# The guards of the fourth and fifth segment stand one tile later in a masked-softmax kernel on eight cores

## The chip, the cores and the metric

The kernel runs on the 8 cores of one Trainium2 chip. Each core takes 1024 of the 8192 rows and runs the same program; nothing is exchanged between cores. The metric is the device time in microseconds (us) of the slowest core; lower is better.

## The reference

For every row i, attention over 8192 entities, where `adj` says which entities count:

```python
scores = (x @ W @ a1)[:, None] + (ent @ W @ a2)[None, :]
e = where(scores > 0, scores, 0.2 * scores)
e = where(adj > 0, e, -9e15)
h = softmax(e, axis=1) @ ent + x
out = layernorm(x + elu(h))
```

`x` is 8192x64, `adj` is 8192x8192 int32 with few ones beside the diagonal, `ent` is 8192x64.

## The kernel before, in words

A core holds entities on the partitions and its 1024 rows on the free axis. The entities are cut into 65 tiles (0 to 64) of 127, and the tiles into five segments of 2, 10, 12, 17 and 24 (`SEGMENTS`), which begin at tiles 0, 2, 12, 24 and 41. Each segment has a softmax of its own with its own shift, its guard; the segments are joined at the end.

What happens to a tile k:

- GpSimd's DMA queue brings `adj` into `mask` as bf16. All 19 transfers are queued in the first 12 us, and the data come in that order.
- VectorE codes the tile (`find_code`, L768) and takes running maxima over the segment (`find_largest`, L784).
- ScalarE writes a relu into one of three score slots in PSUM (`relu`, L412). TensorE adds the coded mask to the slot (`score`, L577) and, in the first tiles of a segment, the guard's row (L583).
- ScalarE takes the exponential out of the slot (L419). Some tiles (15, 18, 21, 27, 31, 35, 39 and some of the last segment) have no relu: VectorE makes their exponent (`make_expo`, L826), and ScalarE takes the exponential of that (L422).
- TensorE weighs the entities with it (`weigh`, L597) two tiles later, and after each pair of tiles sums it for the denominator (`add_up`, L613).

A guard is made while the segment before is still being computed. VectorE folds the maxima of the new segment (`fold_largest`, L792), TensorE turns them into a score slot (`turn_largest`, L549), VectorE reduces them and makes `beta` in five short steps (`make_guard`, L804 to L812), TensorE spreads `beta` (`spread_beta`, L557), and ScalarE keeps it as a row (`keep_beta_row`, L435). The first score of the new segment waits for that row, and SyncE copies the row into the later tiles' masks (L360).

Every engine runs its own list in order, each step held back by semaphores. One table sets all the lists: `USES`, the order in which the three score slots are handed out. It holds the tiles in order, and among them the turn of a guard (`LARGEST`), its spread (`BETA`), the turning back of the sums of the segment before (`SUMS`) and one sum over the entities. `LEADS` says how many tiles ahead of its segment a guard is turned: for segment s+1 right behind tile `FIRST[s+1] - LEADS[s]`. `BETA` comes `BETA_AT` = 2 tiles later. A relu is issued three places of `USES` ahead (`RELU_AHEAD`). Before, guard 3 (of the segment that begins at tile 24) is turned behind tile 18 and spread behind tile 20; guard 4 (tile 41) is turned behind tile 36 and spread behind tile 38.

VectorE's list has a loop of its own over the tiles. `begin[s]` is the tile at which it makes guard s, and from there it spreads the coding, maxima and fold of the next segment evenly over the tiles until the next `begin`:

```python
begin = [0] + [FIRST[s + 1] - LEADS[s] + 1 for s in range(S - 1)]
for k in range(KT):
    s = max(q for q in range(S) if begin[q] <= k)
    ...
    if k == begin[s] and s > 0:
        make_guard(s)
    if not BY_ACT[k]:
        make_expo(k)
    if s + 1 < S:
        here, there = begin[s], begin[s + 1]
        steps = last_step[s + 1] - last_step[s]
        towards_guard(last_step[s] + -(-(k + 1 - here) * steps // (there - here)))
```

After each segment ScalarE copies its two accumulators out of PSUM (`evict_acc`, L442, and `evict_den`, L449), and TensorE's first weighing of the new segment waits for the first of these.

Of the kernel before, what the change touches and what calls it, by code (L numbers as in the profile page):

```python
# [22 lines left out]
NO_ENTITY = 1.0e30  # L23
SEGMENTS = [2, 10, 12, 17, 24]
ON_ACT = [0.34, 1, 0.67, 0.75, 0.6]
LEADS = [1, 3, 6, 5]
ROW_TILES = [2, 3, 4, 3, 6]
T_TILES = [0, 24]
T_AT = [0, 20]
# [30 lines left out]
def build_program(n_rows, n_entities, n_features):  # L60
# [6 lines left out]
    S = len(SEGMENTS)  # L67
    FIRST = [sum(SEGMENTS[:s]) for s in range(S + 1)]
# [52 lines left out]
    with ExitStack() as ctx:  # L121
# [94 lines left out]
        def scores(slot):  # L216
            return z[:, slot].rearrange("p h n -> p (h n)")
# [78 lines left out]
        USES = [(S8, 0), (LARGEST, 0), (BETA, 0)]  # L296
        BETA_USES = {min(FIRST[s] - LEADS[s - 1] + BETA_AT, FIRST[s] - 1): s for s in range(1, S)}
        for k in range(KT):
            s = SEG[k]
            USES.append((TILE, k))  # L300
            if s + 1 < S and k == FIRST[s + 1] - LEADS[s]:
                USES.append((LARGEST, s + 1))
# [381 lines left out]
        def _(dve):  # L684
# [109 lines left out]
            def make_guard(s):  # L794

                def then(ins):
                    ins.then_inc(guard_step, 1)
                    steps[0] += 1
                    dve.wait_ge(guard_step, s * GUARD_STEPS + steps[0])
                steps = [0]  # L800
                T = t_max[:, s, :]
                slot = USES.index((LARGEST, s)) % Z_SLOTS
                dve.wait_ge(largest_turned, s + 1)
                then(nc.vector.tensor_reduce(T, scores(slot).rearrange("p (b c) -> p b c", b=RB), AX_X, ALU.max))  # L804
                part = T_PART_OF[s]
                nc.vector.tensor_scalar(guard_q[:], T, FLOOR, q_shift[:, part:part + 1], ALU.max, ALU.add).then_inc(guard_step, 1)
                steps[0] += 1
                then(nc.vector.scalar_tensor_tensor(out=guard_a[:], in0=T, scalar=FLOOR, in1=s8_shifted[:, part],
                                                    op0=ALU.max, op1=ALU.add))
                then(nc.vector.scalar_tensor_tensor(out=guard_b[:], in0=guard_q[:], scalar=ALPHA, in1=guard_a[:],  # L810
                                                    op0=ALU.mult, op1=ALU.max))
                nc.vector.tensor_scalar(beta[:, s, :], guard_b[:], -1.0 / STRETCH, None, ALU.mult).then_inc(beta_made, 1)  # L812
                if s + 1 < S and T_PART_OF[s + 1] > T_PART_OF[s]:
                    find_w(T_PART_OF[s + 1])

            def sum_entities():
                dve.wait_ge(ent_summed, 1)
                slot = USES.index((ENT, 0)) % Z_SLOTS
                nc.vector.tensor_reduce(ent_sum[:], z[:, slot, 0, 0:CHUNK * F].rearrange("p (k f) -> p f k", f=F), AX_X, ALU.add
                                        ).then_inc(ent_kept, 1)  # L820

            def make_expo(k):

                dve.wait_ge(z_made, k + 1)
                wait_probs_free(dve, k)
                nc.vector.scalar_tensor_tensor(out=probs_of(k), in0=s8_row[:], scalar=t_neg8[:, k:k + 1],  # L826
                                               in1=scores(Z_OF[k]), op0=ALU.max, op1=ALU.add).then_inc(expo_made, 1)
# [23 lines left out]
            def towards_guard(until):  # L851
                nonlocal taken
                for step, where in steps_to_guard[taken:until]:
                    step(*where)
                taken = max(taken, until)
# [10 lines left out]
            def join_guards():  # L866

                dve.wait_ge(beta_made, S)
                then(nc.vector.tensor_scalar(beta_kept[:], t_max[:], FLOOR / 2, 2 * FAR, ALU.is_lt, ALU.mult))
                then(nc.vector.scalar_tensor_tensor(out=beta_kept[:], in0=beta_kept[:], scalar=-FAR, in1=beta[:],  # L870
                                                    op0=ALU.add, op1=ALU.max))
                then(nc.vector.tensor_reduce(beta_all[:], beta_kept[:].rearrange("p s b -> p b s"), AX_X, ALU.min))
                nc.vector.tensor_tensor(scale[:], beta_all[:].rearrange("p (o b) -> p o b", o=1).broadcast_to([P, S, RB]),
                                        beta_kept[:], ALU.subtract).then_inc(scale_args, 1)
                then(nc.vector.tensor_reduce(t_all[:], t_max[:].rearrange("p s b -> p b s"), AX_X, ALU.max))
                then(nc.vector.tensor_scalar(no_edge[:], t_all[:], FLOOR / 2, None, ALU.is_lt))

                nc.vector.tensor_scalar(x_less, x_sb[:], -1.0, None, ALU.add)
# [34 lines left out]

            towards_guard(last_step[0])
            make_guard(0)
            begin = [0] + [FIRST[s + 1] - LEADS[s] + 1 for s in range(S - 1)]
            for k in range(KT):
                s = max(q for q in range(S) if begin[q] <= k)
                if k == ENT_SUM_AT + 1:
                    sum_entities()  # L920
                if k == begin[s] and s > 0:
                    make_guard(s)
                if not BY_ACT[k]:
                    make_expo(k)
                if s + 1 < S:
                    here, there = begin[s], begin[s + 1]
                    steps = last_step[s + 1] - last_step[s]
                    towards_guard(last_step[s] + -(-(k + 1 - here) * steps // (there - here)))
                if k == FIRST[S - 1] + 1:
                    join_guards()  # L930
                if k >= FIRST[S - 1] + JOIN_AT and joins and (joins[0][0] is not join_no_edge or k > ENT_SUM_AT):
                    step, where = joins.pop(0)
                    step(*where)
# [91 lines left out]
```

## Time and profile before

| | us |
|---|---|
| median of 3 timed runs | 201.76 (201.74 to 201.88) |
| the profiled execution's own time | 200.64 |
| its slowest core, first to last instruction (core 1) | 199.1 |
| other cores | 196.7 to 198.7 |

Busy time on the slowest core: TensorE 151.5 us (76% of the span), ScalarE 136.0 (68%), VectorE 129.9 (65%), GpSimd 32.8 (16%). TensorE ran at full clock until the last slices, in which it has little to do. In the profile, "busy" leaves out waiting; the number in brackets at the end of a row of the timeline is the idle time ahead of it, with the instruction that ended it.

### The profile page before, as it was taken

The page shows a single profiled execution, that of the slowest core. Times are in us where ns is not written, and L with a number is a line of the kernel's source. Part 1 is how long each engine was busy: PE and PEld are TensorE (multiplying, and loading weights), DVE is VectorE, ACT ScalarE, POOL GpSimd, SP SyncE. Part 2 cuts the span into 40 slices and gives each one's busy share as a digit, 9 for nine tenths or more (in the row PEclk, how much of TensorE's full clock was granted, in tenths as well). Part 3 has the DMA queues.
Part 4 walks back from the last instruction along what each step waited for, and adds up shares of the span by engine and source line. Part 5 has one row for each costly group of instructions (what it writes and reads, how often), then busy time and mean ns, then how long its engine had stood idle before and what let it go on. Part 6 is the DMA issues. An engine that isn't in the chain of part 4 may idle for free.

```text
span 199.1 us, 2870 instructions; the slowest of 8 cores (196.7 to 199.1 us)
## 1 busy us (share of the span) xinstructions
PE 151.5 (76%) x785; PEld 39.2 (20%) x785; DVE 129.9 (65%) x255; ACT 136.0 (68%) x144; POOL 32.8 (16%) x51
## 2 busy tenths in 40 slices
PE   1405340289997699969999999899999989999700
PEld 0104100211312122312213212221133212222200
DVE  3296679648997897978948695731224494760494
ACT  2003124278897988767999998779899999994210
POOL 7940000000000000000000000000587733600000
PEclk9999999999999999999999999999999999999975
DMA  4999999999999999999999500000579994990001
GB/s 61 200 168 174 163 173 229 222 175 174 184 165 180 173 164 179 178 177 166 186 169 175 106 0 0 0 2 11 211 194 188 195 199 87 193 208 5 3 0 54
DMA packets 5738, 27.34 MB, mean 137 GB/s; under 512 B 892, under 2 KB 986, under 8 KB 4442
## 3 DMA queue, kind: packets, MB, share of 16 engines
q0 software_dynamic: 4752, 24.38, 68.2%
q1 hardware_dynamic: 826, 2.77, 5.6%
q8 instruction: 7, 0.11, 0.2%
q14 instruction: 9, 0.07, 0.2%
q10 hardware_dynamic: 144, 0.00, 0.0%
HBM read 36.49 MB, written 0.26 MB: 185 GB/s over the span
## 4 chain that ended last, share of the span: by engine, by line
PE 45%; DMA 21%; DVE 18%; issue 10%; ACT 2%; POOL 2%; DVEq 1%; another core or an unknown queue 0%; ACTq 0%; POOLq 0%
DMA mask<-adj 21%; PE acc L597 20%; PE z L577 11%; PE acc_den L613 8%; DVE largest L784 4%; DVE mask L768 3%; POOL mask L383 2%; DVE t_raw L716 2%; DVE largest L712 2%; PE z L583 1%; ACT probs L419 1%; DVE largest L792 1%; PE z L549 1%; PE z L630 1%; PE acc_den L623 1%
## 5 line engine op out<-in xcount | busy, mean ns | idle before, releaser
L412 ACT ACTIVATE z<-s_row,t 128x1024 f32<-128x1024 f32 x48 | 53.5, 1114 | 9.1 <-DVE t_max L804 6.0
L597 PE MATMUL acc<-probs,ent_sb 128*64 128x512 f32 x204 | 54.7, 624 | 0.2 <-ACT probs L422 0.2
L419 ACT ACTIVATE probs<-z,t 128x1024 f32<-128x1024 f32 x39 | 42.9, 1108 | 10.0 <-PE z L577 5.8
L577 PE MATMUL z<-mask,score_weights 128*128 128x512 bf16 x130 | 39.4, 396 | 4.4 <-ACT beta_row L435 3.8
L768 DVE TENSOR_SCALAR mask<-mask,w_col 128x1024 bf16<-128x1024 bf16 x65 | 28.9, 481 | 10.1 <-DMA mask<-adj 9.6
L784 DVE TENSOR_TENSOR largest<-largest,mask 128x2048 bf16<-128x2048 bf16 (+1 forms) x24 | 28.7, 1197 | 0.7 <-DVE mask L768 0.5
L613 PE MATMUL acc_den<-probs,ones 128*1 128x512 f32 x188 | 25.8, 591 | 0.0
L826 DVE SCALAR_TENSOR_TENSOR probs<-s_row,t_neg,z 128x1024 f32<-128x1024 f32 x12 | 15.3, 1278 | 15.0 <-PE z L577 15.0
L390 POOL DMA_DIRECT2D mask<-mask x3 | 1.7, 556 | 129.2 <-ACT mask L419 127.8
L422 ACT ACTIVATE probs<-probs,t_col 128x1024 f32<-128x1024 f32 x12 | 13.7, 1145 | 6.5 <-DVE probs L826 6.5
L577 PEld LDWEIGHTS z<-mask,score_weights 128*128 128x128 bf16 x130 | 8.7, 98 | 42.2 <-issue 40.0
L597 PEld LDWEIGHTS acc<-probs,ent_sb 128*64 128x64 f32 x204 | 10.7, 136 | 22.2 <-issue 22.2
L549 PE MATMUL z<-ident_bf,largest 128*128 128x128 bf16 x40 | 3.8, 254 | 14.3 <-DVE largest L792 14.3
L597 PE MATMUL acc<-mask,ent_sb 128*64 128x512 f32 x56 | 14.4, 612 | 0.1
L826 DVE SCALAR_TENSOR_TENSOR mask<-s_row,t_neg,z 128x1024 f32<-128x1024 f32 x5 | 6.4, 1279 | 11.1 <-PE z L583 8.3
L379 POOL TENSOR_TENSOR largest<-largest,ent_sb 128x320 f32<-128x320 f32 x11 | 12.8, 1163 | 0.0
L464 ACT ACTIVATE s_row<-z 128x1024 f32<-128x1024 f32 x1 | 1.0, 1025 | 14.8 <-PE z L533 14.8
L383 POOL DMA_DIRECT2D mask<-adj x19 | 10.2, 630 | 0.3 <-issue 0.3
L419 ACT ACTIVATE mask<-z,t 128x1024 f32<-128x1024 f32 x9 | 9.9, 1101 | 0.3 <-PE z L583 0.3
L804 DVE TENSOR_REDUCE t_max<-z 128x8 f32<-128x1024 f32 x5 | 6.1, 1225 | 5.1 <-PE z L549 5.1
L394 POOL DMA_DIRECT2D mask<-mask x7 | 6.6, 949 | 8.9 <-ACT mask L422 6.3
L583 PE MATMUL z<-beta_row,ones_bf 1*128 1x512 bf16 x36 | 7.6, 421 | 0.0
(116 smaller groups left out, 118.1 us busy)
## 6 DMA issues: line engine op xcount, KB each, us to landing
mask<-adj POOLq DMA_DIRECT2D x8, 1280.0 KB, 76.2
mask<-mask POOLq DMA_DIRECT2D x10, 512.0 KB, 4.9
mask<-adj POOLq DMA_DIRECT2D x4, 768.0 KB, 35.7
mask<-probs POOLq DMA_DIRECT2D x4, 512.0 KB, 7.4
mask<-adj POOLq DMA_DIRECT2D x3, 512.0 KB, 25.5
ent_sb<-ent SPq DMA_DIRECT2D x1, 1312.0 KB, 15.3
mask<-adj POOLq DMA_DIRECT2D x1, 1024.0 KB, 76.4
ent_sb<-ent SPq DMA_DIRECT2D x1, 768.0 KB, 7.6
```

Source lines behind the costliest of these rows:

```text
L379: nc.gpsimd.tensor_tensor(ent_parts, before, ent_sb[:, k:k + CHUNK, :], ALU.add).then_inc(ent_added, 1)
L383: pool.dma_start(mask[:, at:end, :], adj[c, :, i:i + end - at, :]).then_inc(adj_in[q], 16)
L412: nc.scalar.activation(scores(u % Z_SLOTS), s8_row[:], ACT.Relu, bias=t_8[:, k:k + 1]).then_inc(relu_made, 1)
L419: ins = nc.scalar.activation(probs_of(k), scores(slot), ACT.Exp, bias=t_2[:, k:k + 1])
L422: ins = nc.scalar.activation(probs_of(k), probs_of(k), ACT.Exp, bias=t_col[:, k:k + 1])
L577: mm = pe.matmul(z[:, slot, half], score_weights[:], mask[:, k, half_cols(half)], start=not BY_ACT[k], stop=True, skip_group_check=True)
L583: mm = pe.matmul(z[:, slot, half], ones_bf[at:at + 1, :], beta_row[at:at + 1, s % 2, :], start=False, stop=True, skip_group_check=True)
L597: mm = pe.matmul(acc[half * F:(half + 1) * F, :], ent_sb[:, k, :], probs_of(k)[:, half_cols(half)], start=(k == FIRST[s]), stop=(k == FIRS ...
L613: mm = pe.matmul(acc_den[at:at + 1, :], ones[:, 0:1], probs_of(q)[:, half_cols(half)], start=(PAIR[q] == FIRST_ADDED_UP[s]), stop=True, sk ...
L768: nc.vector.tensor_scalar(mask[:, k, :], mask[:, k, :], 0.0, w_col[:, k:k + 1], ALU.is_gt, ALU.mult).then_inc(code_made, 1)
L784: nc.vector.tensor_tensor(to, before, mask[:, first:last + 1], ALU.max).then_inc(largest_made, 1)
L826: nc.vector.scalar_tensor_tensor(out=probs_of(k), in0=s8_row[:], scalar=t_neg8[:, k:k + 1], in1=scores(Z_OF[k]), op0=ALU.max, op1=ALU.add) ...
```

## The change

`LEADS` becomes 5 and 4 for the two last guards, so that `USES`, and with it the lists of TensorE and ScalarE, has the turn and the spread of each one tile later: guard 3 is turned behind tile 19 and spread behind tile 21, guard 4 behind 37 and 39. The old numbers live on as `FOLD_LEADS`, which paces VectorE's coding: at each tile it has the same coding done as before, except at the one tile where the guard used to be made; there it does none, makes the guard at the next tile, and then does both tiles' coding.

```diff
-LEADS = [1, 3, 6, 5]
+LEADS = [1, 3, 5, 4]
+FOLD_LEADS = [1, 3, 6, 5]
...
-            begin = [0] + [FIRST[s + 1] - LEADS[s] + 1 for s in range(S - 1)]
+            begin = [0] + [FIRST[s + 1] - FOLD_LEADS[s] + 1 for s in range(S - 1)]
+            guard_at = [FIRST[s + 1] - LEADS[s] + 1 for s in range(S - 1)]
...
-                if k == begin[s] and s > 0:
-                    make_guard(s)
+                if k in guard_at:
+                    make_guard(guard_at.index(k) + 1)
...
-                if s + 1 < S:
+                if s + 1 < S and k + 1 > begin[s] and (s == 0 or k >= guard_at[s - 1]):
```

The diff adds a line near the top, so each line number of the changed kernel is one higher (L550 is the turn there).

TensorE around guard 3, before. The names are the output and the inputs; `x8` and the like count instructions. The first row is the weighing of tile 16, the second the turn; then tile 19 (score, weighing of 17, sums), tile 20, the spread, and tile 21.

```order
L597 MATMUL acc<-probs,ent_sb 64x512 x2
L549 MATMUL z<-ident_bf,largest 128x128 x8
L577 MATMUL z<-mask,score_weights 128x512 x2
L597 MATMUL acc<-probs,ent_sb 64x512 x2
L613 MATMUL acc_den<-probs,ones 1x512 x4
L577 MATMUL z<-mask,score_weights 128x512 x2
L597 MATMUL acc<-probs,ent_sb 64x512 x2
L557 MATMUL z<-ident_bf,beta 32x128 x8
L577 MATMUL z<-mask,score_weights 128x512 x2
L597 MATMUL acc<-probs,ent_sb 64x512 x2
L613 MATMUL acc_den<-probs,ones 1x512 x4
```

The same stretch of TensorE in the changed kernel, from the weighing of tile 16 to the weighing of tile 20:

```order
L598 MATMUL acc<-probs,ent_sb 64x512 x2
L578 MATMUL z<-mask,score_weights 128x512 x2
L598 MATMUL acc<-probs,ent_sb 64x512 x2
L614 MATMUL acc_den<-probs,ones 1x512 x4
L550 MATMUL z<-ident_bf,largest 128x128 x8
L578 MATMUL z<-mask,score_weights 128x512 x4
L598 MATMUL acc<-probs,ent_sb 64x512 x4
L614 MATMUL acc_den<-probs,ones 1x512 x4
L558 MATMUL z<-ident_bf,beta 32x128 x8
L578 MATMUL z<-mask,score_weights 128x512 x2
L598 MATMUL acc<-probs,ent_sb 64x512 x2
```

The score of tile 19, the weighing and the sums of tile 17 now stand ahead of the turn, and the scores of tiles 20 and 21 stand together behind it. Around guard 4 the same has happened with tiles 37, 38 and 39.

ScalarE around guard 3, before. `z<-s_row,t` is a relu, `probs<-z,t` an exponential out of a slot, `probs<-probs,t_col` the exponential of an exponent that VectorE made (tile 18 at the top, tile 21 near the end), `beta_row<-z` the guard's row. The relus are those of tiles 20, 22, 23 and 24.

```order
L422 ACTIVATE probs<-probs,t_col 128x1024
L412 ACTIVATE z<-s_row,t 128x1024
L419 ACTIVATE probs<-z,t 128x1024 x2
L412 ACTIVATE z<-s_row,t 128x1024
L435 ACTIVATE beta_row<-z 64x512
L412 ACTIVATE z<-s_row,t 128x1024
L422 ACTIVATE probs<-probs,t_col 128x1024
L412 ACTIVATE z<-s_row,t 128x1024
L419 ACTIVATE probs<-z,t 128x1024
```

The same stretch of ScalarE in the changed kernel:

```order
L423 ACTIVATE probs<-probs,t_col 128x1024
L413 ACTIVATE z<-s_row,t 128x1024
L420 ACTIVATE probs<-z,t 128x1024 x2
L413 ACTIVATE z<-s_row,t 128x1024
L423 ACTIVATE probs<-probs,t_col 128x1024
L413 ACTIVATE z<-s_row,t 128x1024
L436 ACTIVATE beta_row<-z 64x512
L413 ACTIVATE z<-s_row,t 128x1024
L420 ACTIVATE probs<-z,t 128x1024
```

The exponential of tile 21 and the relu of tile 23 now stand ahead of the guard's row. Around guard 4 the exponential of tile 39 and the relu of tile 41 do. VectorE's, GpSimd's and SyncE's lists have the same instructions in the same order as before.

## Rows read from the trace of the kernel before

**Rows 1.** Spans of the cores: us from first to last instruction, mean granted TensorE clock.
```profile
core 0: 197.0 us, clock 0.977
core 1: 199.1 us, clock 0.982
```

**Rows 2.** Windows: stretch, length, busy us of PE, PEld, DVE, ACT, POOL, clock.
```profile
87.00:121.00 34.00, 34.00 (x188) 7.83 (x186) 25.40 (x40) 31.29 (x33) 0.00 (x0) 1.00 0.76 132
```

**Rows 3.** Timeline of TensorE around guard 3: start, us, instruction, [idle before, who ended it].
```profile
83.93 1.08 PE L597 MATMUL acc<-probs,ent_sb 128*64 128x512 f32 x4
86.89 0.61 PE L549 MATMUL z<-ident_bf,largest 128*128 128x128 bf16 x8 [1.88 <-DVE largest L792]
87.33 0.59 PE L577 MATMUL z<-mask,score_weights 128*128 128x512 bf16 x2
87.86 1.08 PE L597 MATMUL acc<-probs,ent_sb 128*64 128x512 f32 x4
88.87 1.04 PE L613 MATMUL acc_den<-probs,ones 128*1 128x512 f32 x8
89.84 0.61 PE L577 MATMUL z<-mask,score_weights 128*128 128x512 bf16 x2
...
95.79 0.60 PE L577 MATMUL z<-mask,score_weights 128*128 128x512 bf16 x2
...
104.41 1.94 PE L597 MATMUL acc<-probs,ent_sb 128*64 128x512 f32 x8
```

**Rows 4.** Timeline of VectorE around guard 3.
```profile
87.60 1.23 DVE L804 TENSOR_REDUCE t_max<-z 128x8 f32<-128x1024 f32 x1 [0.86 <-PE z L549]
...
89.62 0.17 DVE L812 TENSOR_SCALAR beta<-guard_b 128x8 bf16<-128x8 f32 x1
89.80 1.81 DVE L768 TENSOR_SCALAR mask<-mask,w_col 128x1024 bf16<-128x1024 bf16 x4
92.52 1.28 DVE L826 SCALAR_TENSOR_TENSOR probs<-s_row,t_neg,z 128x1024 f32<-128x1024 f32 x1 [0.91 <-PE z L577]
```

**Rows 5.** Timeline of ScalarE around guard 3, and its eviction of the accumulator.
```profile
85.44 1.15 ACT L422 ACTIVATE probs<-probs,t_col 128x1024 f32<-128x1024 f32 x1 [1.29 <-DVE probs L826]
...
91.81 1.12 ACT L412 ACTIVATE z<-s_row,t 128x1024 f32<-128x1024 f32 x1
92.95 0.59 ACT L435 ACTIVATE beta_row<-z 64x512 bf16<-64x512 f32 x1
93.63 1.12 ACT L412 ACTIVATE z<-s_row,t 128x1024 f32<-128x1024 f32 x1
94.78 1.15 ACT L422 ACTIVATE probs<-probs,t_col 128x1024 f32<-128x1024 f32 x1
95.83 1.10 ACT L412 ACTIVATE z<-s_row,t 128x1024 f32<-128x1024 f32 x1
...
103.45 0.59 ACT L442 ACTIVATE acc_sb<-acc 128x512 f32<-128x512 f32 x1
```

**Rows 6.** Timeline at the end: from ScalarE's last eviction to TensorE's turning of it.
```profile
187.48 0.60 ACT L442 ACTIVATE acc_sb<-acc 128x512 f32<-128x512 f32 x1 [1.97 <-PE acc L597]
```
```profile
188.22 0.63 PE L639 MATMUL z<-ident,acc_sb 128*128 128x128 f32 x4 [0.91 <-ACT acc_sb L442]
```

**Rows 7.** Timeline of TensorE around guard 4.
```profile
124.44 1.08 PE L597 MATMUL acc<-probs,ent_sb 128*64 128x512 f32 x4
126.46 0.61 PE L549 MATMUL z<-ident_bf,largest 128*128 128x128 bf16 x8 [0.95 <-DVE largest L792]
...
135.36 0.60 PE L577 MATMUL z<-mask,score_weights 128*128 128x512 bf16 x2
```

**Rows 8.** Timeline of VectorE around guard 4: the last step of the guard, then tile 39's exponent.
```profile
129.19 0.17 DVE L812 TENSOR_SCALAR beta<-guard_b 128x8 bf16<-128x8 f32 x1
132.09 1.28 DVE L826 SCALAR_TENSOR_TENSOR probs<-s_row,t_neg,z 128x1024 f32<-128x1024 f32 x1 [2.73 <-PE z L577]
```

**Rows 9.** Timeline of TensorE on core 0, the turn of guard 3.
```profile
84.84 0.61 PE L549 MATMUL z<-ident_bf,largest 128*128 128x128 bf16 x8 [0.75 <-DVE largest L792]
```

## The prediction, made before the changed kernel ran

> **What bounds the kernel now.** I read the spans of the cores first [rows 1]: core 1 is the slowest, so its trace is the one to argue from. The windows come next. From 87 to 121 us TensorE is busy for all 34.00 us, at a granted clock of 1.00, and ScalarE for 31.29 of them [rows 2]. So TensorE sets the pace once the data are there, and ScalarE follows with 2.71 us of air in 34. Any time that TensorE stands idle ahead of this stretch is lost to the end, and any work that keeps it busy there is gained, if ScalarE can go along.
>
> TensorE's timeline shows two such gaps that belong to the change: 1.88 us ahead of the turn of guard 3 [rows 3] and 0.95 us ahead of the turn of guard 4 [rows 7]. Both were ended by VectorE's fold. The reader is to see that the work standing right behind the turn (a score, a weighing, a pair's sums) does not need the fold; it only stands behind it.
>
> **What the change removes: the gap at guard 3.** Prices from start to start [rows 3]: the turn 0.44 us (86.89 to 87.33), a score 0.53, a weighing 1.01, a pair's sums 0.97. The weighing of tile 16 begins at 83.93, so TensorE is free at 84.94. It now goes on with the score of tile 19, the weighing of 17 and the sums, 0.53 + 1.01 + 0.97 = 2.51 us, until 87.45. The fold let the turn begin at 86.89, so it is there by then: the gap is filled whole, and the turn begins 0.56 us later than before. The relu of tile 19 is not late: it now stands directly behind the kept sums of segment 1, ahead of the exponential of tile 17, and all three are done before their readers come to them. If nothing else held TensorE, the 1.88 us, and 0.95 at guard 4, would all be gained.
>
> **What it adds: a longer way through VectorE and ScalarE.** Follow the turn. The reduction begins 0.71 us behind the turn's start and `beta` is made 2.02 us later; the first coding follows 0.18 us on [rows 4]. With the turn at 87.45 the guard is done and VectorE starts coding at 87.45 + 0.71 + 2.02 + 0.18 = 90.36. Four codings stand there, ahead of the exponent of tile 21. The row of four is 1.81 us long with an end of its own; I take 1.60 (0.40 each), and up to 1.73 as the other end. The exponent of tile 21 then begins at 91.96. Before, it began at 92.52 and waited for its score; now its score is ready (it stands directly behind that of tile 20), and the four codings are what it waits for. It takes 1.28 and its reader starts 0.10 later, so ScalarE's exponential of tile 21 begins at 93.34.
>
> Now the order on ScalarE matters. Before, the exponential of tile 21 came behind the guard's row and the relu of tile 23, which ran at 92.95 and 93.63 [rows 5], so nobody waited for VectorE. Now it stands ahead of both. ScalarE, which had no work it was allowed to do for some two us, goes on: exponential 93.34, relu of 23 at 94.39 (1.05 later, as 94.78 to 95.83), row at 95.53 (1.14 later, as 91.81 to 92.95), relu of 24 at 96.21 (0.68 later, as 92.95 to 93.63). Before, the relu of 24 began at 95.83: **ScalarE is 0.38 us late**, where TensorE had been 1.88 us early.
>
> TensorE waits for the relu of tile 23: 94.39 + 1.12 + some 0.12 = 95.63, against 95.79 before [rows 3]. So of 1.88 us it keeps 0.16 at this point. The rest comes back as a new idle time of about 1.6 us ahead of the score of tile 23, whose releaser is ScalarE's relu.
>
> The next meeting of the two is the eviction of segment 2's accumulator. It began at 103.45 [rows 5], and its reader can start 0.74 us behind its start (187.48 to 188.22) [rows 6], at 104.19; TensorE's weighing of tile 24 began at 104.41 [rows 3]. The slack was 0.22 us. ScalarE has no idle time between 95.83 and there in which to catch up, so the eviction is 0.38 late and TensorE 0.38 - 0.22 = 0.16 us late. With the codings at 1.73 it is 0.29; with a little more slack than I read it is nothing. I take +0.16. Behind it I find no tighter place, and ScalarE has idle time again ahead of guard 4, which takes up its lateness.
>
> **The same at guard 4.** TensorE is free at 124.44 + 1.01 = 125.45 and works 2.51 us to 127.96, 1.50 us behind the old turn at 126.46 [rows 7]; the fold is long done. `beta` came 2.73 us behind the turn's start (129.19) [rows 8], so it is at 130.69 now. No codings are left in this segment: the exponent of tile 39 follows at once, at 130.87, where it used to wait until 132.09 [rows 8]. ScalarE: exponential of 39 at 132.25, relu of 41 at 133.30, row at 134.44, by the prices of [rows 5]. The row takes 0.59 and TensorE follows 0.14 to 0.25 later, at 135.17 to 135.28; the score of tile 41 began at 135.36 [rows 7]. I take -0.10. So 0.95 us of idle time ahead of the turn goes, and about 1.1 us of idle time ahead of tile 41 comes, for 0.95 + 0.16 us of TensorE's work done earlier in one run of scores and weighings.
>
> SyncE's copies of the guard's rows go out with the row, 2.6 and 1.9 us later than before; the first score that needs one is that of tile 27 or 47, over 5 us behind the row in both places. GpSimd's queue is untouched. Nothing changes behind tile 42.
>
> **The sum.** +0.16 - 0.10 = +0.06 us: 200.64 becomes 200.70, and the median of 201.76 becomes about 201.8. Its own bounds are -0.3 (both places keep what their scores of 23 and 41 show) and +0.35.
>
> A rule says the opposite: the Trainium skill, "Perfetto Trace Analysis", section "Identifying Performance Opportunities", advises to find the gaps on the engine one optimizes and to make what blocks it start sooner. The trace agrees that these are gaps of the bounding engine (1.88 and 0.95 us). By that rule alone filling them would give up to 2.83 us; the rows say that the same time reappears ahead of tiles 23 and 41.
>
> **Rivals.**
>
> Everything is kept. If the new waits did not arise, 1.88 + 0.95 = 2.83 us would go: 198.9. For it speaks only that TensorE is the busier engine. Against it: ScalarE's order, with the exponential of tile 21 ahead of the relu of tile 23, which I read in the list and not in a duration. 4%.
>
> The fold is later in the timed runs than in this profile. The turn's delay of 0.56 us is 2.51 us of work less the 1.95 us between 84.94 and 86.89. On a core whose fold comes 0.56 us later still, the turn is not delayed at all. Then ScalarE is 0.38 - 0.56 = 0.18 us early, the eviction's slack of 0.22 us is kept as well, and guard 3 gives -0.40, with guard 4 -0.50: 201.3, or 201.1 by the lower bounds. For it: the timed runs are 1.1 us longer than the profiled one, and across cores a longer span goes with a longer gap (core 0: 197.0 us and 0.75 us [rows 1, 9]; core 1: 199.1 and 1.88). Against it: the extra 1.1 us may lie before the data or behind the end. 28%.
>
> The fold is earlier, which is the slower side. On a core with core 0's gap of 0.75 us the turn is delayed by 0.56 + 1.13 = 1.69 us, and all but 0.40 of that reaches TensorE: +1.29 - 0.10 = +1.2 us. It decides where the slowest core's gap is below about 1.5 us (there the sum passes +0.4). In this profile the fast cores have such gaps and 2 us of room to the slowest [rows 1, 9], so they close up behind it without setting the time: 197.0 + 1.2 = 198.2 is under 199.1. If core 1's gap were 1.3 us, +0.6 gives 202.4. The bound of the codings and a slower answer of ScalarE belong here too. 20%.
>
> It does nothing measurable because the lists meet at the same points: that is the forecast itself. 48%.
>
> **Chances and range.** A measurement of this kernel can tell about 0.2%, 0.4 us, from no change. Faster: 0.28 + 0.04 = 0.32, of which I leave 0.02 within the band, 0.30; same 0.50; slower 0.20. The range runs from 201.0 (the later fold with its bounds; full gain and 5% more lie outside) to 202.5 (the earlier fold at a gap of 1.2 to 1.3 us; some 8% lie above).
>
> **What the profile of the changed kernel would show.** The idle time ahead of the turn gone at both guards, the turn about 0.6 us later on core 1 against the weighing of tile 16 plus its old wait. VectorE's exponent of tile 21 directly behind the codings, without waiting for TensorE. A new idle time of about 1.6 us on TensorE ahead of the score of tile 23 with the relu as its releaser, and about 1.1 us ahead of tile 41 with the guard's row. A new one of a few tenths ahead of the weighing of tile 24, ended by the eviction. On ScalarE some 2.4 us of idle time ahead of the exponential of tile 21. The fast cores about 1 us longer than before, the slowest unchanged. I am wrong if the score of tile 23 does not wait, or if TensorE's time lost there is clearly more than 1.9 us: then the size or the place of ScalarE's hold is not as I have it.

## The result and the profile after

The changed kernel takes 204.32 us (median of 4 runs, 203.47 to 204.53) against 201.81 us of the kernel before (201.74 to 201.88). The ratio is 1.0117, with a 95% interval of 1.0086 to 1.0147: slower by 1.2%, about 2.5 us. The prediction was 201.8 us, range 201.0 to 202.5, and gave "slower" 2 chances in 10. It was wrong, and the time is outside its range.

The profiled execution took 204.51 us. Its page, slowest core (core 5):

```profile
span 202.9 us, 2870 instructions; the slowest of 8 cores (199.2 to 202.9 us)
PE 154.4 (76%) x785; PEld 40.0 (20%) x785; DVE 129.6 (64%) x255; ACT 136.3 (67%) x144; POOL 32.8 (16%) x51
...
PEclk9999999999999969999699999999999999999955
```

TensorE is busy for 154.4 us where it was 151.5, though it does the same work. VectorE and ScalarE are as before (129.6, 136.3). The row of the clock says why: the 15th and the 20th slice (5.07 us each, so about 71 to 76 and 96 to 101 us) have a 6.

Spans and mean granted clock of two cores:

```profile
core 2: 199.7 us, clock 0.977
...
core 5: 202.9 us, clock 0.961
```

Before, the cores ran 196.7 to 199.1 us at 0.977 to 0.984, [rows 1] among them. Now TensorE's timeline on core 5 around guard 3, which answers to [rows 3]:

```profile
88.78 1.04 PE L614 MATMUL acc_den<-probs,ones 128*1 128x512 f32 x8
89.75 0.62 PE L550 MATMUL z<-ident_bf,largest 128*128 128x128 bf16 x8
90.21 1.03 PE L578 MATMUL z<-mask,score_weights 128*128 128x512 bf16 x4
...
98.07 1.01 PE L578 MATMUL z<-mask,score_weights 128*128 128x512 bf16 x2 [2.22 <-ACT z L413]
99.01 1.98 PE L598 MATMUL acc<-probs,ent_sb 128*64 128x512 f32 x4
...
102.15 0.60 PE L578 MATMUL z<-mask,score_weights 128*128 128x512 bf16 x2
```

The gap ahead of the turn is gone. The new idle time ahead of tile 23 is there, its releaser the relu (L413), 2.22 us long; it is 2.14 to 2.22 us on all 8 cores. What I had not predicted stands behind it: the two multiplications of the score take 1.01 us where they took 0.60, and the weighing 1.98 where it took 1.08. From score 23 to score 24 are 4.08 us (98.07 to 102.15). The same work took 2.52 on core 1 of the kernel before, from 95.79 [rows 3] to score 24:

```profile
98.31 0.61 PE L577 MATMUL z<-mask,score_weights 128*128 128x512 bf16 x2
```

The windows of core 5 in the changed kernel show it, and a second such place 28 us earlier. Columns as in [rows 2]; behind the clock stand the busy share of the DMA engines and GB/s:

```profile
72.00:74.00 2.00, 2.00 (x8) 0.23 (x4) 2.00 (x4) 0.23 (x1) 0.00 (x0) 0.50 0.98 171
...
96.00:98.00 2.00, 0.00 (x0) 0.00 (x0) 2.00 (x5) 1.98 (x3) 0.00 (x0) 1.00 1.09 181
98.00:100.00 2.00, 1.93 (x6) 0.43 (x6) 2.00 (x5) 1.88 (x3) 0.00 (x0) 0.52 1.04 174
100.00:102.00 2.00, 2.00 (x12) 0.11 (x8) 2.00 (x4) 1.91 (x2) 0.00 (x0) 0.62 0.96 164
102.00:104.00 2.00, 2.00 (x12) 0.41 (x8) 1.39 (x2) 1.91 (x3) 0.00 (x0) 1.00 1.02 178
```

The granted clock is at its lower level (0.5, that is 1.2 of 2.4 GHz) when TensorE comes back from the idle time at tile 23, and stays there for some three microseconds. This happens on all 8 cores: over the window from 92 to 104 us each has a mean of 0.86. The earlier place is tile 12, behind an old wait of 1.83 us for guard 2's row, which the change does not touch:

```profile
70.03 0.59 PE L578 MATMUL z<-mask,score_weights 128*128 128x512 bf16 x2 [1.83 <-ACT beta_row L436]
...
76.26 0.60 PE L578 MATMUL z<-mask,score_weights 128*128 128x512 bf16 x2
```

From tile 12 to tile 14 are 6.23 us here. On core 1 of the kernel before they were 4.69 (69.25 to 73.94), with the same wait of 1.83 us and a clock of 1.00. In this profile 5 of 8 cores fall there (0, 1, 3, 5, 7), in the profile of before none did.

VectorE and ScalarE of core 5, which answer to [rows 4, 5]:

```profile
92.50 0.17 DVE L813 TENSOR_SCALAR beta<-guard_b 128x8 bf16<-128x8 f32 x1
92.67 1.81 DVE L769 TENSOR_SCALAR mask<-mask,w_col 128x1024 bf16<-128x1024 bf16 x4
94.40 1.28 DVE L827 SCALAR_TENSOR_TENSOR probs<-s_row,t_neg,z 128x1024 f32<-128x1024 f32 x1
```

```profile
95.77 1.15 ACT L423 ACTIVATE probs<-probs,t_col 128x1024 f32<-128x1024 f32 x1 [2.49 <-DVE probs L827]
96.83 1.10 ACT L413 ACTIVATE z<-s_row,t 128x1024 f32<-128x1024 f32 x1
97.95 0.59 ACT L436 ACTIVATE beta_row<-z 64x512 bf16<-64x512 f32 x1
```

The chain is the one foreseen: codings, exponent, exponential of 21, relu of 23, row. Guard 4, which answers to [rows 7], and the last turning back, which answers to [rows 6]:

```profile
131.82 0.62 PE L550 MATMUL z<-ident_bf,largest 128*128 128x128 bf16 x8
...
139.14 0.59 PE L578 MATMUL z<-mask,score_weights 128*128 128x512 bf16 x2 [1.22 <-ACT beta_row L436]
...
191.99 0.63 PE L640 MATMUL z<-ident,acc_sb 128*128 128x128 f32 x4 [0.90 <-ACT acc_sb L443]
```

So the two profiled executions, slowest core against slowest core, part as follows:

| start of | before, core 1 | after, core 5 | after minus before | added since the row above |
|---|---|---|---|---|
| score 12 | 69.25 | 70.03 | +0.78 | +0.78, the data's start |
| score 14 | 73.94 | 76.26 | +2.32 | +1.54, lower clock behind tile 12 |
| turn of guard 3 | 86.89 | 89.75 | +2.86 | +0.54 |
| score 23 | 95.79 | 98.07 | +2.28 | -0.58 |
| score 24 | 98.31 | 102.15 | +3.84 | +1.56, lower clock behind tile 23 |
| score 41 | 135.36 | 139.14 | +3.78 | -0.06 |
| last turning back | 188.22 | 191.99 | +3.77 | -0.01 |

The profiled executions differ by 3.87 us (200.64 and 204.51), the medians of the timed runs by only 2.51. One profile of each is therefore not enough, since the fall at tile 12 may come or not. The experiments ask which of the differences belongs to the change.

### The profile page after: what moved, and what is told of

Its sections match the earlier page's. It is cut to its first block, busy times and chain, and to the rows that moved or that the text cites. A ratio compares the mean times of both kernels' runs of the same rounds, so it can differ in the third digit from the quotient of the medians.

```text
span 202.7 us, 2870 instructions; the slowest of 8 cores (199.2 to 202.9 us)
## 1 busy us (share of the span) xinstructions
PE 154.6 (76%) x785; PEld 40.0 (20%) x785; DVE 129.5 (64%) x255; ACT 136.4 (67%) x144; POOL 32.8 (16%) x51
## 4 chain that ended last, share of the span: by engine, by line
PE 65%; DVE 13%; issue 8%; DMA 6%; ACT 6%; DVEq 1%; SPq 1%; ACTq 0%
PE acc L598 28%; PE z L578 16%; PE acc_den L614 12%; DMA x_sb<-x 6%; PE z L584 3%; ACT probs L420 2%; PE z L550 2%; DVE t_max L805 2%; DVE largest L785 2%; DVE mask L769 1%; PE z L631 1%; ACT z L413 1%; ACT beta_row L436 1%; DVE largest L793 1%; PE z L640 1%
## 5 line engine op out<-in xcount | busy, mean ns | idle before, releaser
L413 ACT ACTIVATE z<-s_row,t 128x1024 f32<-128x1024 f32 x48 | 53.5, 1114 | 9.2 <-DVE t_max L805 6.0
L598 PE MATMUL acc<-probs,ent_sb 128*64 128x512 f32 x204 | 56.6, 647 | 0.2 <-ACT probs L423 0.2
L598 PEld LDWEIGHTS acc<-probs,ent_sb 128*64 128x64 f32 x204 | 11.2, 140 | 23.2 <-issue 23.2
L550 PE MATMUL z<-ident_bf,largest 128*128 128x128 bf16 x40 | 3.9, 254 | 11.5 <-DVE largest L793 11.5
L584 PE MATMUL z<-beta_row,ones_bf 1*128 1x512 bf16 x36 | 8.1, 445 | 0.0
```

The source lines that it names most:

```text
L413: nc.scalar.activation(scores(u % Z_SLOTS), s8_row[:], ACT.Relu, bias=t_8[:, k:k + 1]).then_inc(relu_made, 1)
L584: mm = pe.matmul(z[:, slot, half], ones_bf[at:at + 1, :], beta_row[at:at + 1, s % 2, :], start=False, stop=True, skip_group_check=True)
L598: mm = pe.matmul(acc[half * F:(half + 1) * F, :], ent_sb[:, k, :], probs_of(k)[:, half_cols(half)], start=(k == FIRST[s]), stop=(k == FIRS ...
```

## The experiments

Theories. **A**: the loss arises at tile 23, from the new idle time there and the lower clock behind it. **B**: it is the fall at tile 12 with its small gap ahead of the turn, the mechanism of the prediction's third rival. **C**: it is the guard's row, later by 2 us and more, which SyncE copies into the later tiles' masks and for which a score waits. The expectations of the first four runs name theories of their own with the same letters; there B is "the waits alone", and C is chance or is missing. Every ratio below is against the kernel before, on the same chip in the same batch, with its 95% interval. The medians of before were 201.88, 201.81 and 201.75 us in the three batches.

### Guard 3 alone, guard 4 alone

```diff
-LEADS = [1, 3, 5, 4]
+LEADS = [1, 3, 5, 5]
```

> Guard 3 alone stands one tile later (LEADS 1, 3, 5, 5); guard 4 is where it was. Theory A (the loss is at tile 23: a new idle time of about 2.2 us there, behind which TensorE runs some 4 us at a granted clock of 0.5): the whole loss, ratio 1.010 to 1.014, with the low clock on every core behind tile 23. Theory B (both places lose by their waits): about half, 1.005 to 1.007. Theory C (the loss came from the low clock at tile 12, which the edit doesn't touch, and is chance): within 0.3% of before.

```diff
-LEADS = [1, 3, 5, 4]
+LEADS = [1, 3, 6, 4]
```

> Guard 4 alone stands one tile later (LEADS 1, 3, 6, 4). Theory A: 0.1 us faster to nothing, ratio 0.998 to 1.001: 0.95 us of idle time ahead of the turn goes and 1.1 to 1.2 us ahead of tile 41 comes, with no fall of the clock. Theory B: 1.005 to 1.007. Theory C: within 0.3% of before.

Measured: guard 3 alone 204.42 us, 1.0127 [1.0105, 1.0148]; guard 4 alone 201.63 us, 0.9993 [0.9979, 1.0007]. The whole loss is guard 3's. At guard 4 the gap of 0.95 went and 1.22 us of idle time came ahead of tile 41, with no fall of the clock behind it on any core.

Guard 4 alone also gives what the profile of before lacked: cores that fell at tile 12 with guard 3 in its old place. TensorE on its core 7:

```profile
69.84 0.59 PE L578 MATMUL z<-mask,score_weights 128*128 128x512 bf16 x2 [1.83 <-ACT beta_row L436]
...
76.08 0.61 PE L578 MATMUL z<-mask,score_weights 128*128 128x512 bf16 x2
...
87.85 0.61 PE L550 MATMUL z<-ident_bf,largest 128*128 128x128 bf16 x8 [0.73 <-DVE largest L793]
...
96.75 0.60 PE L578 MATMUL z<-mask,score_weights 128*128 128x512 bf16 x2
...
99.27 0.61 PE L578 MATMUL z<-mask,score_weights 128*128 128x512 bf16 x2
...
189.10 0.63 PE L640 MATMUL z<-ident,acc_sb 128*128 128x128 f32 x4 [0.91 <-ACT acc_sb L443]
```

Measured from score 12, which takes the start out: the turn comes at 18.01 us, score 23 at 26.91, score 24 at 29.43, the last turning back at 119.26. In the changed kernel, core 5: 19.72, 28.04, 32.12, 121.96. With both cores fallen at tile 12, the change costs +1.71 at the turn, +1.13 at tile 23 and +2.69 at tile 24, and +2.70 at the end. On cores that did not fall at tile 12 (core 2 of guard 4 alone and of the changed kernel, score 12 at 68.97 and 68.29) the last turning back is at 118.13 and 120.62: +2.49. Both agree with the 2.51 us of the timed runs. So by the rows the loss is made of two parts on either kind of core: about 0.7 to 1.1 us that the gap of the old kernel was too small to pay for, and 1.5 us of lower clock. (Of the +2.49 some 0.2 us are in neither part.)

### The idle time at tile 23 filled

Eight multiplications by zeros into the denominator's bank, whose result is zero, ahead of score 23 in the changed kernel. `FILL` has other entries in later runs:

```diff
+FILL = {23: 8}
...
+                for _ in range(FILL.get(k, 0)):
+                    pe.matmul(acc_den[:], zeros_bf[:], mask[:, k - 4, 0:BANK], start=False, stop=True, skip_group_check=True)
...
+            nc.vector.memset(zeros_bf[:], 0.0)
```

> The changed kernel, with eight more matmuls on TensorE (bf16, 128x128 zero weights on a coded tile, 512 columns, added to the denominator's accumulator, so the result stays) ahead of the score of tile 23, where it would stand idle 2.2 us; at 0.22 us each they take some 1.75 us of that and the relu of tile 23 still ends the wait. Theory A: the granted clock stays at 1.00 there, and 1.5 to 2 us of the loss of 2.5 us go, ratio 1.002 to 1.005. Theory B: the waits are the same, so the time stays at 1.011 to 1.013.

Measured: 207.91 us, 1.0273 [1.0233, 1.0314]. The clock stays at 1.00 across tile 23 on all cores, and yet the kernel is slower, not faster: the run missed its expectation of 1.002 to 1.005. TensorE on its core 0, four tiles on:

```profile
105.45 0.59 PE L582 MATMUL z<-mask,score_weights 128*128 128x512 bf16 x2 [1.99 <-DMA mask<-beta_row]
105.97 3.61 PE L602 MATMUL acc<-probs,ent_sb 128*64 128x512 f32 x8
```

Its windows:

```profile
98.00:104.00 6.00, 5.46 (x28) 1.01 (x26) 2.73 (x5) 5.82 (x7) 0.00 (x0) 1.00 1.03 179
105.00:112.00 7.00, 6.55 (x24) 1.31 (x24) 5.77 (x9) 4.56 (x6) 0.00 (x0) 0.76 0.89 159
```

Tile 27 is the first whose mask gets the guard's row by SyncE's copy. TensorE waits 1.99 us for it (0.81 to 1.99 over the cores), and on 6 cores the clock falls behind that wait instead; on cores 0, 2 and 5 it falls again behind a wait of 1.57 us at tile 41. Behind the first, eight weighing instructions take 3.61 us where they took 1.94 in [rows 3]. This is the copy that the prediction had set aside because its reader is over 5 us away.

### The four codings behind the exponent of tile 21

The other way to shorten the idle time at tile 23: VectorE makes the exponent of tile 21 first.

```diff
-                if s + 1 < S and k + 1 > begin[s] and (s == 0 or k >= guard_at[s - 1]):
+                if s + 1 < S and k + 1 > begin[s] and (s == 0 or k >= guard_at[s - 1]) and k != guard_at[2]:
```

> The changed kernel, with VectorE's four codings behind guard 3 moved to behind the exponent of tile 21. The exponent comes 1.6 to 1.7 us sooner, so ScalarE's exponential and the relu of tile 23 do, and TensorE's idle time ahead of tile 23 falls from 2.2 to about 0.5 us. Theory A: no fall of the clock there, ScalarE no longer late; with the gap ahead of the turn filled this is 1 to 1.5 us faster than before, ratio 0.992 to 0.996. Theory B (waits alone): of the loss of 2.5 us the 1.6 us of the wait go, ratio 1.004. If neither holds, and the loss is elsewhere, it stays at 1.012.

Measured: 203.17 us, 1.0075 [1.0056, 1.0094], slower than the 0.992 to 0.996 expected. Core 1 (SPq is SyncE's queue of transfers):

```profile
95.41 0.59 ACT L436 ACTIVATE beta_row<-z 64x512 bf16<-64x512 f32 x1
95.53 0.59 PE L578 MATMUL z<-mask,score_weights 128*128 128x512 bf16 x2 [0.50 <-ACT z L413]
96.08 2.30 SPq L361 DMA_DIRECT2D mask<-beta_row  x2
...
105.27 0.59 PE L578 MATMUL z<-mask,score_weights 128*128 128x512 bf16 x2 [1.61 <-DMA mask<-beta_row]
```

The idle time at tile 23 is 0.50 us and the clock does not fall there on any core. A third of the loss is gone; the wait for the copy at tile 27 (1.39 to 2.17 us, no fall behind it) has taken most of its place. From the copies' issue to the score that they release are 9.19 us (96.08 to 105.27; 8.98 to 9.75 over the cores). In the kernel before, core 1, the issue and score 27 stand here:

```profile
93.61 1.74 SPq L360 DMA_DIRECT2D mask<-beta_row  x2
...
103.87 0.60 PE L577 MATMUL z<-mask,score_weights 128*128 128x512 bf16 x2
```

That is 10.26 us apart. If the copies took as long there as here, which is an estimate, only 0.5 to 1.3 us were to spare. So **both** A and C hold TensorE, one behind the other, and taking one away shows the other.

### The copy taken away

With more tiles whose row TensorE adds itself, SyncE's copy is first needed two tiles later. Four kernels have it: before, and the changed kernel with the zeros, with the codings moved, and as it is.

```diff
-ROW_TILES = [2, 3, 4, 3, 6]
+ROW_TILES = [2, 3, 4, 5, 6]
```

> The kernel before, with the fourth segment's first five tiles instead of its first three taking the guard's row by matmul (ROW_TILES 2, 3, 4, 5, 6), so that the copied row is first needed by tile 29. A control: two more tiles of 2 matmuls at 0.16 us each on a busy TensorE, 0.64 us, ratio 1.002 to 1.004. If the copied row had held the kernel before, it would be below 1.000.

> The changed kernel with the fillers ahead of tile 23 and, besides, five instead of three tiles of the fourth segment taking the guard's row by matmul. Theory D (two things hold the changed kernel behind guard 3 at nearly the same time: the low clock behind the gap at tile 23, and the guard's copied row, which lands some 10 us after ScalarE has made it while the adjacency streams, and is awaited by tile 27; take one away and the other holds): now both are gone, no wait for the copy, and the time falls from 207.9 to 202.9 to 204.0, ratio 1.005 to 1.010. Theory E (the fillers themselves cost the time): it stays above 1.02.

> The changed kernel with the codings behind tile 21's exponent and with five tiles of the fourth segment taking the row by matmul. Theory D: the wait of 1.4 to 2.2 us at tile 27 goes and 0.64 us of matmuls come: ratio 0.998 to 1.003, against 1.0075 without it. If the wait at tile 27 hid behind another (ScalarE's own pace), it stays at 1.006 or more.

> The changed kernel with two more tiles of the fourth segment that get the guard's row from TensorE itself (tiles 27 and 28), so that no score near tile 27 waits for SyncE's copy. These two tiles alone cost 1.0032 in the kernel before. My theory: no wait at tile 27, but the 2.2 us ahead of tile 23 and the lower clock level behind it stay, and they hold the time by themselves: 1.010 to 1.016. The rival, that the copy is what sets the end and the clock's fall is hidden in it: the loss falls to that of the two tiles and the first wait's remainder, 1.003 to 1.007.

| kernel | median, us | ratio |
|---|---|---|
| before, with two more row tiles | 202.37 | 1.0032 [1.0009, 1.0056] |
| changed, zeros at tile 23, two more row tiles | 204.67 | 1.0151 [1.0130, 1.0173] |
| changed, codings moved, two more row tiles | 202.14 | 1.0002 [0.9975, 1.0028] |
| changed, two more row tiles | 204.81 | 1.0156 [1.0137, 1.0174] |

The first is the price of the two tiles. The third is the decisive one: with the idle time at tile 23 cut to 0.50 us, the clock kept there, and no wait at tile 27, the loss is gone, and that with the tiles' price still in it. Its core 5 from score 23 to score 24:

```profile
96.89 0.59 PE L578 MATMUL z<-mask,score_weights 128*128 128x512 bf16 x2 [0.50 <-ACT z L413]
...
99.39 0.60 PE L578 MATMUL z<-mask,score_weights 128*128 128x512 bf16 x2
```

The fourth leaves only A, at 1.0156, 1.2% above the price of the tiles: **what happens at tile 23 is enough for the whole loss of the changed kernel**, as its expectation had it; the rival's 1.003 to 1.007 is refuted. With A gone and C left, the kernel is 0.75% slower than before (the codings moved). The two do not add up. The reason I see, which is argued and not tried, is that the lower clock at tile 23 delays TensorE until the copy has nearly landed: in the changed kernel only core 4 waits for it, 0.36 us. In the fourth kernel, core 5, scores 23 and 24 of A once more:

```profile
97.84 0.96 PE L578 MATMUL z<-mask,score_weights 128*128 128x512 bf16 x2 [2.21 <-ACT z L413]
...
101.93 0.60 PE L578 MATMUL z<-mask,score_weights 128*128 128x512 bf16 x2
```

The second missed its expectation of 1.005 to 1.010. Its clock is kept at tile 23 and there is no wait at tile 27, as meant. Core 3, the slowest:

```profile
98.56 0.59 PE L582 MATMUL z<-mask,score_weights 128*128 128x512 bf16 x2 [0.60 <-ACT z L415]
...
101.06 0.60 PE L582 MATMUL z<-mask,score_weights 128*128 128x512 bf16 x2
...
139.32 0.59 PE L582 MATMUL z<-mask,score_weights 128*128 128x512 bf16 x2 [1.72 <-ACT beta_row L438]
```

From score 23 to score 24 are 2.50 us, where the fourth kernel needs 4.09: the price of the lower clock is gone. But all 8 cores now wait 1.72 us ahead of tile 41 where it was 1.22, and score 23 itself comes 0.22 us later. On the cores that fell at tile 12 (0, 1, 3 and 6, the three slowest among them) 0.72 us are left of the 1.59 at the last turning back, counted from score 12. On the four others (2, 4, 5 and 7) the clock falls behind the wait at tile 41. Core 4:

```profile
136.34 0.59 PE L582 MATMUL z<-mask,score_weights 128*128 128x512 bf16 x2 [1.72 <-ACT beta_row L438]
```

```profile
138.00:144.00 6.00, 6.00 (x28) 0.83 (x24) 1.28 (x1) 3.82 (x5) 1.93 (x3) 0.76 0.27 91
```

So the timed runs of the second and the fourth kernel hardly differ (1.0151 and 1.0156): with the lower clock at tile 23 switched off, other losses stand in its place. Part of the longer wait comes from VectorE and is shown with the next runs.

### Tile 12's idle time filled

The zeros once more, seven of them, in the 1.83 us ahead of tile 12: in the kernel before, in the changed kernel, and in the two best versions so far.

```diff
+FILL = {12: 7}
```

> The kernel before, with seven more matmuls of zero weights on TensorE ahead of tile 12, where it stands idle for 1.83 us in every trace. In some cores of some executions the granted clock falls to its lower level behind that gap (five of eight in the changed kernel's profile, three of eight in that of guard 4 alone, none in the profile of before). If that is what sets the slowest core of the timed runs: the clock stays at 1.00 there in all cores, and the median falls from 201.9 to 200.6 to 201.0, ratio 0.994 to 0.996, with spreads smaller. If it is not: 0.999 to 1.001.

> The changed kernel with the same seven multiplications by zeros ahead of tile 12. It asks how much of the loss hangs on the core whose clock is at its lower level behind tile 12 (the rival of a small gap ahead of the turn). My theory: the idle time of 2.2 us ahead of tile 23, the lower clock level behind it, and the copy of the guard's row to tile 27 are there on all cores whether tile 12 was slow or not, so the loss of 1.2% stays against the kernel with the multiplications alone (0.9976): 1.007 to 1.011 against the kernel before. If the loss came mainly from the small gap on the core that is late from tile 12, most of it goes: 0.998 to 1.003.

> The kernel before with guard 4 alone moved (guard 3 stays behind tile 18) and seven multiplications by zeros (into the denominator's bank, their result is zero) that TensorE does in the idle time ahead of the score of tile 12. It is the candidate for a version that beats both kernels. Guard 4 alone measured 0.9993 and the seven multiplications alone 0.9976. If the two are independent, as I hold, the ratio is 0.9955 to 0.998, with no lower clock level behind tile 12 on any core, some 1.0 to 1.2 us of idle time ahead of tile 41 and none ahead of the turn of guard 4. The rival: guard 4's shift only shows no loss because its slack was taken up on cores that were late from tile 12; then the ratio is 1.000 or above.

> The changed kernel with all three remedies: the four codings behind the exponent of tile 21, two more tiles with a row from TensorE, and the seven multiplications ahead of tile 12. Without the last it measured 1.0002, of which 0.0032 are the price of the two tiles. If the three are independent: 0.996 to 0.999, no lower clock level behind tile 12 or 23 on any core. If the move of guard 3 gains nothing by itself even without its new waits, it is no better than the multiplications alone with the two tiles' price, 1.000 to 1.001.

| kernel with zeros at tile 12 | median, us | ratio |
|---|---|---|
| before | 201.11 | 0.9976 [0.9952, 0.9999] |
| changed | 204.41 | 1.0146 [1.0119, 1.0173] |
| guard 4 alone moved | 200.96 | 0.9976 [0.9952, 1.0000] |
| changed, codings moved, two more row tiles | 201.06 | 0.9965 [0.9943, 0.9988] |

In none of them does the clock fall at tile 12 on any core. Core 1 of the first:

```profile
68.54 1.69 PE L569 MATMUL acc_den<-mask,zeros_bf 128*128 128x512 bf16 x7
70.44 0.59 PE L581 MATMUL z<-mask,score_weights 128*128 128x512 bf16 x2 [0.22 <-ACT beta_row L437]
```

That fall costs about 0.2% of the kernel before, less than the 0.4 to 0.6% expected if it set the timed runs alone. But it does not carry the loss of the change: taken away there, the loss is not smaller, even larger than the 1.007 to 1.011 expected. **B is refuted** as far as it needs the fall at tile 12. The small gap ahead of the turn is there without the fall too (0.74 and 0.77 us on cores 6 and 5 of the first version). Guard 4's move gains nothing that can be told (0.9976 with and without it, in different batches), near the slow end of its expectation. The fourth version is within its expectation, and no better than the first beyond the intervals. But it still pays for the two tiles: the zeros and the tiles together would give 1.001 (0.9976 + 0.0032), and it measured 0.9965 [0.9943, 0.9988]. So guard 3's move may gain some 0.4% once both of its waits are gone; this compares batches, and is an indication only.

The zeros have a price of their own. VectorE, core 7 of the changed kernel with them:

```profile
90.79 0.17 DVE L818 TENSOR_SCALAR beta<-guard_b 128x8 bf16<-128x8 f32 x1
91.32 1.67 DVE L774 TENSOR_SCALAR mask<-mask,w_col 128x1024 bf16<-128x1024 bf16 x4 [0.36 <-issue]
92.91 1.27 DVE L832 SCALAR_TENSOR_TENSOR probs<-s_row,t_neg,z 128x1024 f32<-128x1024 f32 x1
...
96.57 0.59 PE L582 MATMUL z<-mask,score_weights 128*128 128x512 bf16 x2 [2.43 <-ACT z L415]
```

Between `beta` and the instruction behind it stand 0.36 us in which VectorE waited for nothing that the profile shows. They stand behind guard 3's `beta` on all 8 cores of all six kernels with the zeros, and behind guard 4's on all cores of the five in which that guard stands one tile later, and on no core of the eight others. What these six add to VectorE's list is one instruction near its start, the memset. In the changed kernels that place is in the very chain that ends at tiles 23 and 41: 2.43 us instead of 2.22, and 1.57 instead of 1.22. It fits a part of the miss of the changed kernel with zeros at tile 12 and a part of that of the version with zeros at tile 23 and two more row tiles. Why one instruction more brings the pause was not tried.

## Why the prediction was wrong, point by point

**The gap ahead of the turn is filled at both guards.** Right. On a core without the fall at tile 12 and on one with it the turn stands directly behind the sums (89.75 on core 5).

**The chain through VectorE and ScalarE.** Right in its order and nearly in its size. The reduction begins 0.73 us behind the turn (0.71 taken), `beta` 2.02 us later. The four codings take 1.73 to the start of the exponent (92.67 to 94.40), the other end of my bound where I took 1.60; ScalarE's exponential follows at 95.77, 1.37 behind the exponent's start and not 1.38. ScalarE idled 2.49 us, for which I had "some 2.4".

**The new idle time ahead of tile 23, about 1.6 us.** Right in place and releaser, too small in size: 2.14 to 2.22. On core 5 score 23 comes 8.32 us behind the turn (98.07 - 89.75), where I had 95.63 - 87.45 = 8.18: 0.14 us too short. The rest lies in TensorE's own work from the turn to score 23. It ended at 95.85 (98.07 - 2.22), 6.10 us behind the turn. By the rows of before it is the 8.90 us between the turn and score 23 [rows 3] less the 2.51 that were moved ahead, 6.39, and I had never written that sum out. 8.18 - 6.39 is 1.79 us of idle time, where I wrote about 1.6; with 0.14 more at one end and 0.29 less at the other it is the 2.22. By itself that costs nothing, since the end of the idle time is what counts.

**The price of a stay at idle: the first step that failed.** I counted the new idle time at its length. It costs its length and 1.5 us more, since the granted clock is at 0.5 for the score and the weighing behind it. The trace of before gave no such row behind the 1.88 and 1.83 us waits, where the clock is 1.00. I read that as "no price". At tile 12 it was one execution in which the wait happened to pass; ahead of the turn the clock fell in no profile, behind waits of up to 2.05 us, and that said nothing for a wait at another place. The Trainium skill, "TensorE: Matmul & The Clock Gate", section "Part 1: The HAM clock gate", says that the array's clock is at its lower level when the engine has been idle, and that the point at which it comes up again varies between runs of one kernel. The traces agree with the first behind the idle time at tile 23, on all 8 cores. Of the second they show the like for the fall: 0 of 8 cores in one profile and 5 of 8 in another fell behind the same 1.83 us at tile 12. By my estimate from rows alone, the price of 1.56 us (4.08 less 2.52) on the sum of +0.06 would have put the median at 203.4 (201.76 + 1.62), outside my range.

**The gap on the slowest core: the second step that failed.** "The turn begins 0.56 us later" holds for core 1's gap of 1.88 us only. The timed runs of before are 1.1 us longer than its profiled execution. I saw that and weighed it for a later fold, the 28% rival. The runs show the opposite: cores late from tile 12 have a gap of 0.73 us, and of the profile's own eight cores, six had 0.75 to 1.67. There the turn comes 1.3 to 1.7 us later and 0.7 to 1.1 reach tile 23. That is the third rival's mechanism, priced there at +1.2 us at a gap of 0.75, and given 20%. Its own price was about right (1.13 measured on fallen cores). With the lower clock it makes the 2.5 us. Its reason was not, since the fall at tile 12 is not needed for it.

**"The first score that needs one is that of tile 27 or 47, over 5 us behind the row": the third step that failed.** The score of tile 27 is 10.26 us behind the copies' issue, but the copies took 8.98 to 9.75 us while `adj` was streaming (codings moved), so by this estimate there were 0.5 to 1.3 us of slack and not 5. In the changed kernel core 4 waits for them:

```profile
104.45 0.59 PE L578 MATMUL z<-mask,score_weights 128*128 128x512 bf16 x2 [0.36 <-DMA mask<-beta_row]
```

It is a step that failed without setting the time here; where the idle time at tile 23 was cut to 0.50 us, it held the kernel at 1.0075.

**Eviction and end of guard 3.** No wait of the weighing of tile 24 for the eviction shows; TensorE was late by itself. My +0.16 was not tested by this kernel.

**Guard 4, -0.10 us.** Right: 1.22 us of idle time ahead of tile 41 (about 1.1 predicted), -0.06 in the table, and 0.9993 [0.9979, 1.0007] for this part alone.

**"Nothing changes behind tile 42", and the forecast as a whole.** The first is right: from score 41 to the last turning back 52.86 us before and 52.85 after. The second is not: I said that I would be wrong if the time lost at tile 23 was "clearly more than 1.9 us", and it was.

What stays open: how the timed loss divides between the idle time at tile 23 and the lower clock behind it. The price of the clock is read from rows (4.08 against 2.52), and the sum of the two parts agrees with the timed ratio. But in the one pair of kernels in which the clock at tile 23 was kept and no copy was waited for (zeros at tile 23 with two more row tiles, against the same without zeros), the medians are 204.67 and 204.81 us, since the wait ahead of tile 41 grew. The run that removes the loss takes away 1.7 us of the idle time and the fall together. Nor is it known why the clock falls behind one wait and not behind another as long.

## What to carry to other kernels

An idle time moved to another place is not worth its length alone. Where two waits of 0.95 and 1.88 us become waits of 1.22 and 2.22, look at the granted clock behind each wait of that length, on every core and in more than one execution. Before an idle time is filled, measure it on every core: what its removal costs later is paid in full, what it gives is only as much as the gap on the core that sets the time. And when a transfer is said to have slack, take its time from issue to the waiting instruction with the traffic beside it, not the distance in the list.

Three versions are faster than both kernels, by 0.24 to 0.35% of the time before (two of the intervals end at 0.9999 and 1.0000): each has the zeros at tile 12. The simplest is the kernel before with those alone.

## What the runs showed of the hardware

- The granted clock fell behind the idle time ahead of tile 23 (1.83 to 2.43 us) on every core of the four kernels that have it; behind the same 1.83 us at tile 12 on 0 to 5 of 8 cores, other ones in each execution; behind 1.22 us at tile 41 on none, behind 1.72 us there (zeros at tile 23, two more row tiles) on 4 of 8. But it fell on no core behind the 1.39 to 2.17 us at tile 27 of the version with the codings moved, nor behind up to 2.05 us ahead of guard 3's turn (before, with two more row tiles, core 5). So the length of one wait alone does not decide it. Each fall lasted some three microseconds and cost 1.5 us.
- With multiplications by zeros in the idle time the clock stayed at 1.00. The zeros need not be of use to the result.
- SyncE's copies of the guard's row, small as they are, released their reader 8.98 to 9.75 us (codings moved, over the cores) and 8.39 to 9.58 us (zeros at tile 23) after their issue, while the adjacency matrix was streaming.
- A single instruction added at the start of VectorE's list went with a pause of 0.36 us, charged to "issue", some 90 us later, on all 8 cores of six kernels. Whether it is the cause was not tried.
